# Tridiagonal steps of a batched eigensolver: scale factors formed ahead of the turned dots, pair rows summed by VectorE, root first at panel ends

**Profiler page.** How to read it: one execution, slowest core, us unless ns; L and a number is a source line. 1 busy time by engine, 2 the same in 40 slices (tenths; PEclk the granted TensorE clock), 3 DMA queues, 4 the chain that set the end, 5 groups by cost and what they waited for, 6 DMA issues and landing times.

```text
span 1702.8 us, 32048 instructions; the slowest of 8 cores (1691.2 to 1702.8 us)
## 1 busy us (share of the span) xinstructions
PE 742.6 (44%) x9305; PEld 568.2 (33%) x9305; DVE 1398.2 (82%) x10079; ACT 329.2 (19%) x1587; POOL 84.9 (5%) x189
## 2 busy tenths in 40 slices
PE   5777888888777726952970000201030004001017
PEld 2445556666666614422860000100020003000016
DVE  7888887777777777798889999697889897998983
ACT  1222222222222235234331111000000000000004
POOL 0000000000000011113211111100000000000000
PEclk9998765555555557885565555555555555555558
DMA  5000000000000000000000000000000100001000
GB/s 152 3 2 3 3 3 3 2 3 2 3 2 3 3 1 1 1 1 1 1 1 1 0 1 1 4 0 16 0 1 1 31 1 0 1 1 62 0 1 13
DMA packets 12197, 13.83 MB, mean 8 GB/s; under 512 B 4243, under 2 KB 10862, under 8 KB 11510
## 3 DMA queue, kind: packets, MB, share of 16 engines
q1 hardware_dynamic: 12022, 11.79, 2.5%
HBM read 11.11 MB, written 0.67 MB: 7 GB/s over the span
## 4 chain that ended last, share of the span: by engine, by line
DVE 60%; PE 29%; issue 6%; DMA 2%; ACT 2%; SPq 1%; DVEq 0%; POOL 0%; POOLq 0%; ACTq 0%
PE psum L2112 5%; DVE leaf_lanes L633 2%; PE psum L2108 2%; PE psum L2163 2%; PE psum L2136 2%; DVE early L1163 2%; PE psum L2169 2%; DVE leaf_lanes L646 2%; PE psum L1759 2%; DVE leaf_lanes L640 2%; PE psum L2101 1%; DVE dots L348 1%; DVE early L1205 1%; DMA early<-rows_dram 1%; DVE gs L363 1%
## 5 line engine op out<-in xcount | busy, mean ns | idle before, releaser
L1430 PE MATMUL psum<-plane,early 128*128 128x128 f32 x24 | 5.8, 424 | 251.2 <-DVE early L1327 145.6
L1396 PE MATMUL psum<-plane,g_key 8*128 8x8 f32 x3 | 0.8, 255 | 210.5 <-DVEq L853 210.5
L1419 PE MATMUL psum<-plane,g_rows 8*128 8x8 f32 x12 | 2.2, 254 | 200.9 <-DVEq L1124 200.9
L1430 PEld LDWEIGHTS psum<-plane,early 128*128 128x128 f32 x24 | 4.7, 224 | 251.8 <-issue 251.8
L2112 PE MATMUL psum<-u_rows,select 128*128 128x122 f32 (+47 forms) x316 | 85.0, 360 | 0.0
L2163 PE MATMUL psum<-plane,u_rows 128*128 128x128 f32 x126 | 55.1, 437 | 57.7 <-DVE u_rows L370 57.2
L2144 PE MATMUL psum<-anode,v_masked 128*2 128x127 f32 (+62 forms) x2016 | 69.6, 270 | 14.3 <-DVE anode L357 14.0
L2112 PEld LDWEIGHTS psum<-u_rows,select 128*128 128x128 f32 x316 | 75.8, 294 | 0.0
L2112 PEld LDWEIGHTS psum<-w_rows,select 128*128 128x128 f32 x316 | 73.8, 298 | 0.4
L1396 PEld LDWEIGHTS psum<-plane,g_key 8*128 8x128 f32 x3 | 0.5, 163 | 212.4 <-DVEq L853 212.4
L2112 PE MATMUL psum<-w_rows,select 128*128 128x122 f32 (+47 forms) x316 | 70.5, 332 | 0.0
(11 more groups left out here) (711 smaller groups left out, 3113.5 us busy)
## 6 DMA issues: line engine op xcount, KB each, us to landing
early<-rows_dram SPq DMA_DIRECT2D x1, 1536.0 KB, 8.5
plane<-planes SPq DMA_DIRECT2D x1, 1344.0 KB, 12.7
front_weights<-conv2T SPq DMA_DIRECT2D x1, 1088.0 KB
early<-rows_dram SPq DMA_DIRECT2D x1, 1024.0 KB, 4.7
early<-rows_dram SPq DMA_DIRECT2D x2, 384.0 KB, 6.6
adj_n<-adj SPq DMA_DIRECT2D x1, 512.0 KB, 5.4
adjT_n<-adjT SPq DMA_DIRECT2D x1, 512.0 KB, 9.9
f_x<-x SPq DMA_DIRECT2D x1, 512.0 KB, 8.1
```

**Starting point.**

| what | value |
|---|---|
| device time, median of 3 | 1705.45 us (1702.43 to 1705.65) |
| the profiled execution | 1704.86 us |
| its span on the slowest core | 1702.8 us (cores 1691.2 to 1702.8) |
| busy, slowest core | VectorE 82%, TensorE 44%, ScalarE 19%, GpSimd 5% |
| TensorE clock in 40 slices of 42.6 us | 9998765555555557885565555555555555555558 |
| chain that ended last | VectorE 60%, TensorE 29%, issue 6%, DMA 2%, ScalarE 2% |

**Task.**

```python
x = _layernorm(x + _L0_gnn_ref(x, adj, ...))
x = _layernorm(x + _L1_gnn_ref(x, adj, ...))
# _L2_gnn_ref, 64 graphs of 128 nodes, float32:
    deg = jnp.sum(A, axis=-1)   # A is adj, for 64 graphs
    d_isqrt = jax.lax.rsqrt(deg)
    Lap = deg[..., :, None] * jnp.eye(n) - A
    Lap_norm = d_isqrt[..., :, None] * Lap * d_isqrt[..., None, :]
    _, U = jnp.linalg.eigh(Lap_norm)
    agg = jnp.einsum('bmn,bmd->bnd', U, features)
    h = jax.nn.relu(jnp.einsum('bnd,hd->bnh', agg, W0) + b0)
    out = jnp.einsum('bnh,oh->bno', h, W1) + b1
    ret = jnp.einsum('bnm,bmo->bno', U, out)
x = _layernorm(x + _L3_gnn_ref(x, adj, ...))
```

**Patch.** VectorE forms the reciprocal of `m` and `nT` (both scale factors of `u`) before it turns `dots`, not after. The pair rows of PSUM are summed into `pair_rows` by VectorE (in a panel's second step they are copied), where ScalarE copied them; TensorE then places each new pair with a fresh start and loads the rows back only in a panel's last step. At a panel's end ScalarE takes the next step's root and weights before it copies the three planes of pair rows, and VectorE finishes `u_rows` and the factors before it adds the update to `anode`.

```diff
--- before.py
+++ after.py
@@ -320,7 +320,7 @@
             def diagonal(k):
                 lp.go(v.scalar_tensor_tensor(d_[:, k + 1:k + 2], firsts[:, k:k + 1], c2, moved[:, k + 1:k + 2], ALU.mult, ALU.add))
 
-            def step(k, k_panel, first):
+            def step(k, k_panel, first, second):
                 live, tail = slice(k + 1, N), slice(k + 2, N)
                 raw = x_rows[:, k % RING, :]
                 u_row, x1 = raw[:, live], raw[:, k + 1:k + 2]
@@ -342,34 +342,43 @@
                 lp(v.reciprocal(inverse, root))
                 lp(v.scalar_tensor_tensor(twice, s2, inverse, root, ALU.mult, ALU.add))
                 n_d = lp.go(v.tensor_tensor(delta, twice, t1, ALU.mult))
-                if not first:
-
-                    v.wait_ge(S("dots_ps"), k - k_panel)
-                    v.transpose(dots[:, :], dots_ps).then_inc(S("dots_in"), 1)
                 lp.after(n_d)
                 n_m = lp.go(v.scalar_tensor_tensor(m, x1, delta, s2, ALU.mult, ALU.add))
                 n_u = lp.go(v.tensor_tensor(u1, x1, delta, ALU.add))
+                lp.after(n_m)
+                n_m = lp.go(v.reciprocal(m, m))
+
+                v.wait_ge(S("x_node_ps"), k + 1)
+                lp.after(n_u)
+                lp.go(v.tensor_copy(x1, u1))
+                lp.after(n_m)
+                n_m = lp.go(v.tensor_tensor(nT, nmask, m, ALU.mult))
+                if not first:
+
+                    v.wait_ge(S("pair_rows_ps"), k)
+                    rows_in = pair_rows[:, 0, live]
+                    if second:
+                        v.tensor_copy(rows_in, pair_rows_ps[:, 0, live]).then_inc(S("pair_rows_in"), 1)
+                    else:
+                        v.tensor_tensor(rows_in, rows_in, pair_rows_ps[:, 0, live], ALU.add).then_inc(S("pair_rows_in"), 1)
+                    v.wait_ge(S("dots_ps"), k - k_panel)
+                    v.transpose(dots[:, :], dots_ps).then_inc(S("dots_in"), 1)
+                lp.after(n_m)
+                n_q = lp.go(v.tensor_tensor(q, nT, u1, ALU.mult))
+                if k >= RING:
+
+                    v.wait_ge(S("u_placed"), k - RING + 1)
+                at = max(k + 1 - RING, 0)
+                v.tensor_scalar(u_rows[:, k % RING, at:], raw[:, at:], nT, None, ALU.mult).then_inc(S("u_row"), 1)
+                lp.go(v.tensor_scalar(half_nT, nT, 0.5, None, ALU.mult))
+                lp.after(n_q)
+                lp.go(v.tensor_tensor(q_nT, q, nT, ALU.mult))
                 if first and k_panel:
 
                     v.wait_ge(S("update_ps"), TILES * k_panel)
                     trailing = anode[:, :, k:N].rearrange("p (s h) n -> p s h n", h=PER)
                     change = psum[:, UPDATE_BANK:UPDATE_BANK + TILES, 0:PER * (N - k)].rearrange("p s (h n) -> p s h n", h=PER)
                     v.tensor_tensor(trailing, trailing, change, ALU.add).then_inc(S("update_read"), 1)
-
-                v.wait_ge(S("x_node_ps"), k + 1)
-                lp.after(n_u)
-                n_1 = lp.go(v.tensor_copy(x1, u1))
-                lp(v.reciprocal(m, m))
-                lp(v.tensor_tensor(nT, nmask, m, ALU.mult))
-                n_q = lp.go(v.tensor_tensor(q, nT, u1, ALU.mult))
-                lp.go(v.tensor_scalar(half_nT, nT, 0.5, None, ALU.mult))
-                if k >= RING:
-
-                    v.wait_ge(S("u_placed"), k - RING + 1)
-                at = max(k + 1 - RING, 0)
-                v.tensor_scalar(u_rows[:, k % RING, at:], raw[:, at:], nT, None, ALU.mult).then_inc(S("u_row"), 1)
-                lp.after(n_q)
-                lp.go(v.tensor_tensor(q_nT, q, nT, ALU.mult))
 
                 v.wait_ge(S("base_in"), k + 1)
                 v.wait_ge(S("product_ps"), TILES * (k + 1))
@@ -391,7 +400,7 @@
             v.tensor_copy(x_rows[:, 0, 1:], psum[:, BASE_BANK, 1:N]).then_inc(S("x_row"), 1)
             for k_panel, (b0, size) in enumerate(PANELS):
                 for u in range(size):
-                    step(b0 + u, k_panel, u == 0)
+                    step(b0 + u, k_panel, u == 0, u == 1)
             last = N - 3
             diagonal(last)
             v.wait_ge(S("update_ps"), TILES * len(PANELS))
@@ -2066,33 +2075,37 @@
             every_column = v_masked[:, :, :, :].rearrange("p i h c -> p i (h c)")
             own, unit = (every_column[:, :, n * PER::2 * PER + 1] for n in range(2))
 
-            def rows_copied(n_copy, at, count):
+            def rows_copied(n_copy, at):
                 a.wait_ge(S("pair_rows_ps"), n_copy)
-                a.copy(pair_rows[:, 0:count, at:], pair_rows_ps[:, 0:count, at:]).then_inc(S("pair_rows_in"), 1)
+                a.copy(pair_rows[:, :, at:], pair_rows_ps[:, :, at:]).then_inc(S("pair_rows_in"), 1)
+
+            def root_and_weights(k):
+                a.wait_ge(S("root_wanted"), k + 2)
+                a.activation(gs_h[:, 0:1], history[:, 0, k:k + 1], ACT.Sqrt).then_inc(S("root_ready"), 1)
+                a.wait_ge(S("x_node_ps"), k + 1)
+                a.copy(own, slots_of(x_turned)).then_inc(S("x_weights"), 1)
 
             n_copy = 0
+            root_and_weights(0)
             for k_panel, (b0, size) in enumerate(PANELS):
                 for u in range(size):
                     k = b0 + u
                     if u:
                         a.copy(unit, ident[:, k + 1:k + 2].unsqueeze(1).broadcast_to([N, TILES, PER]))
-                    a.wait_ge(S("root_wanted"), k + 2)
-                    a.activation(gs_h[:, 0:1], history[:, 0, k:k + 1], ACT.Sqrt).then_inc(S("root_ready"), 1)
-                    a.wait_ge(S("x_node_ps"), k + 1)
-                    a.copy(own, slots_of(x_turned)).then_inc(S("x_weights"), 1)
-                    if u:
+                        root_and_weights(k)
                         a.wait_ge(S("w_node_ps"), k - k_panel)
                         a.copy(right_col(2 * u - 2), by_plane(w_turned)).then_inc(S("w_column"), 1)
                         n_copy += 1
-                        rows_copied(n_copy, k + 1, 1)
                     a.wait_ge(S("base_ps"), TILES * (k + 1))
                     a.copy(base_row[:, k + 1:], psum[:, BASE_BANK, k + 1:N]).then_inc(S("base_in"), 1)
                     a.wait_ge(S("u_node_ps"), k + 1)
                     if u < size - 1:
                         a.copy(right_col(2 * u + 1), by_plane(u_turned))
                     a.copy(pairs_of(vnode[:, :, k]), slots_of(u_turned)).then_inc(S("u_column"), 1)
+                if b0 + size < N - 2:
+                    root_and_weights(b0 + size)
                 n_copy += 1
-                rows_copied(n_copy, b0 + size, 3)
+                rows_copied(n_copy, b0 + size)
 
         def t_tridiagonal(t):
 
@@ -2165,9 +2178,9 @@
                     planes_now = range(1 if u < size - 1 else 3)
                     after = slice(k + 1 + (u < size - 1), N)
                     for n in planes_now:
-                        if u:
+                        if u == size - 1:
                             t.matmul(pair_rows_ps[:, n, after], (ident, swap[:, 0, :], swap[:, 1, :])[n], pair_rows[:, 0, after], start=n == 0, stop=False)
-                        ins = placed(n, after, u_rows[:, k % RING, :], 2 * u + (n > 0), not u and n == 0, False)
+                        ins = placed(n, after, u_rows[:, k % RING, :], 2 * u + (n > 0), u < size - 1, False)
                     ins.then_inc(S("u_placed"), 1)
                     if u < size - 1:
 
```

**Effect.** Change in run time: +1.6%.

The changed kernel takes 1731.35 us (median of 4 runs, 1730.77 to 1732.29) beside 1705.55 us: a ratio of 1.0156, 95% interval 1.0138 to 1.0174. It is slower by 26 us.

What follows compares the result with a forecast made beforehand. The prediction took the 126 elimination steps to be bound by a ring: VectorE's row, TensorE, ScalarE's `base_row` copy, VectorE's `red`. Sum: 1705 + 24 + 3 - 3 - 4 = 1725 us, range 1705 to 1740.

Steps and rivals of the forecast that it cites:

- In an early step only 0.15 us lies between the copy's end and `red`: Early elimination steps, nearly full clock: the later transpose of `dots` delays `red` 0.7 us; 0.6 us for 40 steps, plus 24.
- Later at half clock the factors fit into a wait of 0.53 us: Later elimination steps: moved work mostly fits VectorE's 0.53 us wait before the transpose; about 0.05 us in 60 steps, plus 3.
- At panel ends `red` waits for `base_row` behind the update: Panel ends: earlier root stops a 2.89 us wait, but `red` still waits for `base_row`; 0.2 us in 15, minus 3.
- The dropped reload may keep the full clock longer: TensorE in elimination steps: dropping the reload's two matmul passes a step may make full clock last longer; minus 4 us, estimated.

**Why the prediction was right, and which of its terms were not.**

The main cause of the outcome is where one instruction stands in VectorE's list. VectorE takes its list in order, and the turn of `dots`, a transpose of 0.21 us, releases TensorE, whose matmuls release ScalarE's copy of `base_row`, which releases VectorE's `red`. The change put five small operations, three of them dependent on each other, and the pair-row sum ahead of that turn. With the sum and the turn put back ahead of the small operations and everything else of the change kept, the kernel took 1681.46 us instead of 1731.35: the late turn costs 50 us and hides a gain of 24 us over the kernel before (1705.5).

The prediction gave 1725 us (1705 to 1740), slower; the time is 1731.35, ratio 1.0156 (1.0138 to 1.0174). Step by step ("early steps" counted at full level are the 40 from the third of a panel on in the first seven panels):

- *In an early step only 0.15 us lies between the copy's end and `red`; with the turn at 0.93 us after `delta` instead of 0.08, `red` comes 0.7 later; 24 us in 40 steps.* Right, in mechanism and in size. The turn came 0.91 after `delta`, `red` 0.63 later than before, and the four early steps that ran at full level in both kernels went from 4.15 to 4.77 us. Steps at the low level in both lost half of that, 0.32 us each. Of the 34.8 us lost in steps 1 to 53, some 22 are left for the late turn itself when the clock's part below is taken off (an estimate).
- *Later at half clock the factors fit into a wait of 0.53 us: plus 3 us.* The mechanism was right, size and sign of the sum were off. The 63 late ordinary steps became 6.5 us shorter (264.6 to 258.1): steps with 58 columns stayed as they were, but the forecast took them for all; wider ones grew (4.39 to 4.48 us in the panel from step 54 on), and narrower ones fell from 4.06 to 3.74 us in the last panel. Behind the turn the factors are gone from VectorE's list, which had held up `red` before: in the last panel it came 2.11 us after `delta`, now 1.74. The forecast did not see that this gain grows as the rows narrow. With the new order alone, on the old data path, the late ordinary steps took 251.4 us. The removed reload has no part in this: with its work put back into the changed kernel they took 258.2.
- *At panel ends `red` waits for `base_row` behind the update, which keeps its place, whatever the root does: minus 3 us.* The size came out, the reason is open. The nine late ones became 3.6 us shorter in the changed kernel (67.7 to 64.1); with the turn in its old place they took 67.0 us, with the root first and with the root last alike. So the root gained nothing there, and 2.9 of the 3.6 us come with the late turn; the root was not moved alone in the changed kernel. Nor does the update keep its place: the change moves it behind the factors. In the changed kernel VectorE still waits 2.05 us for it, so the move costs nothing there.
- *The dropped reload may keep the full clock longer: minus 4 us.* This step failed, in sign. The full level was lost earlier: it held in 4 of 40 early steps instead of 28. In 24 early steps it fell from the full level to the low one, and they lost 0.89 us each. In the changed kernel a step at the low level takes some 0.31 us more than its neighbour at full level (4.83 and 5.17, 4.78 and 5.09, 4.68 and 4.96), which over 24 steps makes 7 us; with 5 us at the early panel ends (43.9 us instead of 39.0) the clock cost about 12 us, by estimate. The late turn is the larger cause of its fall: with the sum and the turn put back, 28 steps ran at full level. That it acts through TensorE's wait ahead of the dots matmuls, 0.86 us at full level, is likely but not shown alone: two unused matmuls in that wait raised the 4 steps to 18 (and made the whole slower, 1741.54 us), but they were work as well. And the missing work counts too: put back in its place it raised the 4 steps to 12, and the 28 to 33 with the turn in its old place.

The terms as measured are about 22 + 12 - 6.5 - 3.6 = 24 us, those predicted 24 - 4 + 3 - 3 = 20. The sum came within 6 us of the time partly by luck: the clock was 16 us dearer than forecast and the late steps 10 us cheaper.

On the clock, the Trainium skill ("TensorE: Matmul & The Clock Gate", Part 1: The HAM clock gate) says that the low level is the resting state and that recent activity of TensorE releases it. By that rule a TensorE with less work or longer waits tends to lose the full level, and the trace agrees: 28 steps, then 4.

What the prediction did not see at all is that the pair-row sum on VectorE is free if it stands ahead of an early turn. With the sum and the turn put back ahead of the small operations, the 22 early steps that ran at full level in this kernel and in the one before took 4.11 us instead of 4.19: the scale factors ran while TensorE applied the dots, and `red` waited for nothing.

Left open: how much of the 24 us comes from the sum's move, the shorter waits in VectorE's list and ScalarE's spared copy, one by one. Of the reload it is known that, with the turn in its old place, its removal is worth 7.7 us at half clock (250.1 against 242.4 in the late ordinary steps), and that the early steps take 4.6 us of it back (233.7 against 238.3, 33 against 28 steps at full level), so that the kernel with the reload's work (1683.55 us) and the one without (1681.46) aren't told apart. Nor was it tried how much of the clock's fall is the wait's alone, or what the root is worth in the changed kernel by itself.

**What to carry to other kernels.**

In a ring of engines, order each list by what other engines wait for: the instruction that releases another engine goes first, and operations that only the engine itself needs go behind it, where they run in the other's shadow. A wait in the profile is free space only in the stage that shows it; the same order took 13 us off the late steps, where TensorE was late, and cost 0.44 us a step in early ones at full level, where it was not (with the sum ahead of the turn too, 0.62). And a wait that is costliest in the list (33 us for the root) may cost nothing, if the next thing on the path ends later anyway: with the turn in its old place, late panel ends took 67.0 us with that wait and without it.

**What the runs showed of the hardware.**

Less work on TensorE did not keep its clock up. A pair of matmul passes of about 0.37 us a step at full level, its result unused, raised the number of early steps at full level from 4 to 12 and, in the faster order, from 28 to 33. Added work is free only where it fits into a wait: two filler matmuls took 0.69 us at full level, within the wait, and at the low level they took 1.17 us and delayed the next ones from 0.35 to 0.89 us after the turn. On VectorE, an instruction on 128 x 1 elements that waits for the result of the one before it starts 0.19 to 0.26 us after that one's start (the reciprocal of the root, `twice` and `delta` in the changed kernel), one that doesn't wait 0.07 us after it, though each lasts at least 0.15:

```profile
60.39 0.15 DVE L342 RECIPROCAL gs<-gs 128x1 f32<-128x1 f32 x1
60.58 0.22 DVE L343 SCALAR_TENSOR_TENSOR gs<-history,gs 128x1 f32<-128x1 f32 x1
60.84 0.16 DVE L344 TENSOR_TENSOR history<-gs 128x1 f32<-128x1 f32 x1
...
61.42 0.15 DVE L353 COPY x_rows<-history 128x1 f32<-128x1 f32 x1
61.49 0.15 DVE L355 TENSOR_TENSOR gs<-gs 128x1 f32<-128x1 f32 x1
```
